# A transformer layer over images and text: an odd image's first pixel refill and two GpSimd subtractions change their place in the order

**Trace summary.** One profiled execution on the slowest core, in us unless ns is written; L12 is line 12 of the kernel. 1 busy time (PEld: TensorE's weight loads), 2 busy tenths in 40 slices (PEclk: granted clock), 3 DMA queues, 4 the chain that ended last, 5 costly groups with the idle time before them and its releaser, 6 DMA issues.

```text
span 1646.1 us, 40257 instructions
## 1 busy us (share of the span) xinstructions
PE 1553.8 (94%) x11985; PEld 1508.5 (92%) x11985; DVE 1153.8 (70%) x3047; ACT 945.8 (57%) x2717; POOL 814.3 (49%) x1588
## 2 busy tenths in 40 slices
PE   5699999999999999999999999999999999999996
PEld 4599999999999999999999999999999999999986
DVE  3576777777677777676777676777767777777663
ACT  3465565666556566565656556566555656656552
POOL 1254545554545554455464454555454455445453
PEclk9799999999999999999999999999999999999997
DMA  5110212111021211112111011211112121111000
GB/s 165 44 45 21 55 40 59 47 46 39 22 58 47 57 43 44 29 40 59 47 48 50 20 48 46 59 48 45 36 25 59 47 56 44 42 31 41 29 18 15
DMA packets 44159, 74.78 MB, mean 45 GB/s; under 512 B 7060, under 2 KB 41176, under 8 KB 41432
## 3 DMA queue, kind: packets, MB, share of 16 engines
q1 hardware_dynamic: 44120, 74.28, 17.1%
HBM read 47.85 MB, written 17.89 MB: 40 GB/s over the span
## 4 chain that ended last, share of the span: by engine, by line
PE 74%; DVE 8%; issue 8%; POOL 7%; ACT 2%; DMA 1%; POOLq 0%; DVEq 0%; SPq 0%; ACTq 0%
PE attention L618 12%; PE attention L619 11%; PE attention L620 11%; PE feed_forward L756 10%; PE feed_forward L757 9%; PE transposing L623 8%; PE feed_forward L788 5%; PE feed_forward L791 5%; PE transposing L642 3%; POOL rstd L475 2%; DVE bn L1306 1%; POOL hid_T_lo L535 1%; POOL one_over_norm L531 1%; DVE patches_T_lo L1236 1%; DVE feed_forward_parts L1356 1%
## 5 line engine op out<-in xcount | busy, mean ns | idle before, releaser
L535 POOL TENSOR_TENSOR hid_T_lo<-feed_forward_parts,hid_T_hi 128x256 fp32r<-128x256 f32 (+1 forms) x384 | 306.4, 808 | 99.6 <-ACT hid_T_hi L993 99.6
L788 PE MATMUL feed_forward<-w_down_T_hi,hid_T_hi 128*128 128x256 f32 (+1 forms) x864 | 216.8, 290 | 14.7 <-POOL hid_T_lo L535 14.7
L1356 DVE TENSOR_TENSOR feed_forward_parts<-feed_forward_parts,feed_forward 128x256 f32<-128x256 f32 (+1 forms) x384 | 165.1, 430 | 93.4 <-PE feed_forward L757 80.2
L756 PE MATMUL feed_forward<-z_T_hi,w_up_T_hi 128*128 128x256 f32 (+1 forms) x768 | 225.8, 312 | 1.5 <-DVE feed_forward_parts L1348 0.9
L1348 DVE SCALAR_TENSOR_TENSOR feed_forward_parts<-feed_forward_parts,feed_forward 128x256 f32<-128x256 f32 (+1 forms) x384 | 167.1, 435 | 85.3 <-ACT feed_forward_parts L1070 81.3
L756 PE MATMUL feed_forward<-z_T_hi,w_gate_T_hi 128*128 128x256 f32 (+1 forms) x768 | 218.5, 303 | 1.1 <-DVE z_T_lo L1236 1.1
L470 POOL TENSOR_TENSOR minus_mean<-mean_var,minus_one 128x2 f32<-128x2 f32 (+1 forms) x128 | 25.1, 196 | 379.5 <-DVE mean_var L1316 249.1
L993 ACT ACTIVATE hid_T_hi<-feed_forward_parts 128x256 fp32r<-128x256 f32 (+1 forms) x384 | 164.5, 428 | 83.7 <-DVE feed_forward_parts L1356 83.5
L791 PE MATMUL feed_forward<-w_down_T_hi,hid_T_lo 128*128 128x256 f32 (+1 forms) x864 | 211.8, 284 | 0.0
L757 PE MATMUL feed_forward<-z_T_lo,w_up_T_hi 128*128 128x256 f32 (+1 forms) x768 | 208.1, 290 | 0.0
L757 PE MATMUL feed_forward<-z_T_lo,w_gate_T_hi 128*128 128x256 f32 (+1 forms) x768 | 207.8, 289 | 0.0
(11 more groups left out here) (153 smaller groups left out, 4819.9 us busy)
## 6 DMA issues: line engine op xcount, KB each, us to landing
raw_pixels<-in_x SPq DMA_DIRECT2D x32, 1176.0 KB
out_h<-result SPq DMA_DIRECT2D x64, 256.0 KB, 2.1
x_rem_stacked<-x_split_rem_hi SPq DMA_DIRECT2D x128, 32.0 KB, 1.9
h<-in_txt SPq DMA_DIRECT2D x64, 60.0 KB, 1.7
x_rem_stacked<-x_split_rem_lo SPq DMA_DIRECT2D x64, 32.0 KB, 2.3
h_rem_next<-in_txt SPq DMA_DIRECT2D x64, 17.0 KB
result<-x_norm_rem_next SPq DMA_DIRECT2D x16, 68.0 KB
h_rem<-h_rem_next SPq DMA_DIRECT2D x16, 68.0 KB
```

Source lines behind the costliest of these rows:

```text
L535: nc.gpsimd.tensor_tensor(hidT[1][:, c, 0:ff_cols], hid[HID(m_par, c)][:, 0:ff_cols], hidT[0][:, c, 0:ff_cols].bitcast(F32), ALU.subtract) ...
L756: nc.tensor.matmul(dst, weights[0], right[0], start=start, stop=False)
L788: nc.tensor.matmul(dst, hi, wdT[0][:, c, :], start=c == 0, stop=False)
L1356: nc.vector.tensor_tensor(hid[HID(m_par, c)][:, 0:ff_cols], ga[c % 2][:, 0:ff_cols], fb[(2 * c + 1) % 3][:, 0:ff_cols], ALU.mult).then_inc ...
```

**Timings so far.**

| What | Value |
| --- | --- |
| Median of three runs | 1647.8 us |
| Profiled execution: its own time, its span | 1647.89 us, 1646.1 us |
| TensorE matmul busy | 1553.8 us (94%) |
| VectorE busy | 1153.8 us (70%) |
| ScalarE busy | 945.8 us (57%) |
| GpSimd busy | 814.3 us (49%) |
| Chain that ended last, share by engine | PE 74%, DVE 8%, issue 8%, POOL 7%, ACT 2%, DMA 1% |

**Computes.**

```python
h = patches(x) @ W_embed + b_embed + pos_embed        # 64 x 196 x 256
h = concatenate([h, txt], axis=1)                     # 64 x 273 x 256
...
def _L0_attn_ref(x, Wq, Wk, Wv):                      # x = layernorm(h)
    q, k, v = x @ Wq.T, x @ Wk.T, x @ Wv.T
    attn = softmax(q @ k.T)
    y = attn @ v + x
    return y / norm(y)
...
def _L0_ffn_ref(x, w_gate, w_up, w_down):             # x = layernorm(h), hidden 768
    return (silu(x @ wg.T) * (x @ wu.T)) @ wd.T
...
h = h + attn_block
h = h + ffn_block
```

**Modification.** Three reorderings; no instruction is added or removed. In odd images TensorE transposes refill 0 ahead of the first attended product, in place of between the first and the second, and VectorE subtracts for refill 0 ahead of both attended sums, in place of behind them. In every fourth image GpSimd computes the feed-forward low part 3 ahead of the inverse norm. In even images GpSimd computes the feed-forward low parts 4 and 5 ahead of the low part of x's first tile.

```diff
@@ GpSimd, odd_slot @@
                 gather_u_rem(n, s.j)
+                if s.last_j:
+                    low(3)
                 inverse_norm(n, s.last_j, s.quad)
-                low(3)
+                if not s.last_j:
+                    low(3)
                 low(4)
                 low(5)
@@ GpSimd, even_slot @@
                 low(3)
-                if s.ahead:
-                    x_lo(n + 1, s.m_par, 0)
                 low(4)
                 low(5)
+                if s.ahead:
+                    x_lo(n + 1, s.m_par, 0)
                 inverse_std_and_shift(1, n, False, 0)
@@ TensorE, odd_slot @@
                 ups(3)
-                attend(n, 0)
                 fills(0)
-                attend(n, 1)
+                for t in range(T):
+                    attend(n, t)
                 gates(4)
@@ VectorE, odd_slot @@
                 gates(3)
+                fills(0)
                 add_attended(n, s.j, s.par, 0)
                 ups(3)
                 add_attended(n, s.j, s.par, 1)
-                fills(0)
                 gates(4)
```

More of the change, by code:

```diff
@@ L600, in even_slot @@
                 low(3)
+                low(4)
+                low(5)
                 if s.ahead:
                     x_lo(n + 1, s.m_par, 0)
-                low(4)
-                low(5)
                 inverse_std_and_shift(1, n, False, 0)
```

**Forecast.** TensorE, busy for 94% of the span, was taken to bound the kernel. From 1647.8 us, 4 us for ordinary odd images and 3 us for fourth images came off, giving 1641 us, between 1632 and 1648.5.

**Outcome.** The edit saved 0.84% of the run time.

The changed kernel takes 1635.42 us (median of four runs, 1634.26 to 1637.10), against 1647.80 us before. It is 12.4 us faster; 6.8 us had been forecast, and the time lies inside the forecast range. The ratio on record is 0.9916, with a 95% interval of 0.9903 to 0.9929; that of these two medians is 0.9925.

What follows compares the result with a forecast made beforehand.

Steps and rivals of the forecast that it cites:

- Ordinary odd images: Odd images without remainder work: token low parts and next projection gain VectorE's up-product waits, 0.25 us each, 4 us for 16.
- the fifth gate: VectorE in odd images: waits for ScalarE behind both squares, so it was to start where it did before.
- the first sum's slip: VectorE in odd images: the refill's 0.58 us low part, waiting for ScalarE, delays the first attended sum by 0.2 us.
- VectorE's waits for up-products: VectorE in ordinary odd images: the only gain for token low parts and the next projection, estimated 0.25 us.
- TensorE's second wait: TensorE ahead of the second token transposition: 12.3 us for the refill's low part, to go as that lies 1 us earlier.
- filled first wait: TensorE ahead of the first attended product: 8.5 us for low parts of weighed sums, to be filled by the refill's transpositions.
- Fourth images: Images finishing the remainders: one GpSimd low part fewer beside VectorE's adds; both moves give 0.2 us, 16 times, 3 us.
- more waiting at the remainder rows: TensorE in fourth images: its gain becomes waiting, since the end hangs on the remainder's sum, inverse norm and normalisation.
- Even images: GpSimd's swap of low parts there lies off TensorE's path and brings nothing.
- The other side: Late refill low part holds back the first attended sum 0.3 us in 31 odd images; near 1653 us, slower chance 0.12.

**Why the prediction was too small.**

The direction and both places were right: the main cause of the 12.4 us is that the first refill's transpositions now fill a wait of TensorE in the odd images, and the second cause is that GpSimd no longer runs beside VectorE's second add of the normalised sum in every fourth image, in which the remainders of four images are finished. (A refill is a part of the next pixels' transposition; ScalarE writes its high part, VectorE subtracts to get the low part.) Run alone, the refill move took the kernel from 1647.53 to 1639.86 us (ratio 0.9951), and GpSimd's third low part ahead of the inverse norm, alone, to 1646.06 us (0.9989). What failed were sizes, and the paths that they were worked out from.

- **Ordinary odd images: an estimated 0.25 us each, 4 us in all for 16. Measured 0.38 us; 15 of the 16 gave it, 5.9 us in all.** The prediction held that the fifth gate, behind both squares on ScalarE, would start where it did. It started 0.15 us earlier. The step that failed was to count the order of the refill on VectorE only: on ScalarE its high part had stood in front of the first square (it ran at 879.11, the square at 879.57 of the trace before); with the refill earlier it is out of the way, so the first sum's slip of 0.19 us did no harm, and the second sum, 0.14 us earlier, took the second square and the tanh along. VectorE's waits for up-products, which had been put at 0.25 us, gave 0.20 us more: the next projection came 0.35 us earlier.
- **VectorE's half mattered little.** The prediction had TensorE's second wait, for the refill's low part, go because VectorE subtracts earlier. With VectorE's subtraction put back behind both sums and TensorE's refill first, the kernel took 1637.58 us; ordinary odd images still took 22.97 us (22.92 with both halves, 23.30 before), and fourth images 25.15 us (25.28 with both). Compared with that run the whole change has 6.3 us less waiting for the refill's low part, but 4.0 us more for the gate ahead of up-products and 3.0 us more for GpSimd's copy ahead of the remainder's attended product. Only the filled first wait was a real gain.
- **Fourth images: an estimated 0.2 us from both moves, 3 us in all. Measured 0.34 us; 15 of the 16 gave it, 5.1 us in all.** The refill move alone shortened them by 0.18 us, the third low part alone by 0.16 us. The prediction named the right mechanism, one GpSimd subtraction fewer beside VectorE's adds, but added the two gains up too low, because it took TensorE's gain to turn into more waiting at the remainder rows. That wait did not grow (10.4 us before, 10.0 us after). What ended a fourth image was VectorE, which works from the first add to the low parts of the next projection without a pause: its second such low part started 25.13 us into the image before and 24.79 us after, and TensorE's next score product stood 0.06 us behind its end both times. The add takes 0.47 us with GpSimd idle, 0.63 us when a subtraction is ending beside it and 0.95 us when one has just begun. With GpSimd held back until both adds were done, the first add, too, took 0.48 us and the kernel 1628.02 us.
- **Even images: nothing, as forecast.** They took 22.38 and 26.48 us, 22.39 and 26.51 us before. There the change only moved the slow add: in image 0 of four the first add fell from 1.02 to 0.48 us and the second rose from 0.70 to 0.89 us.
- **The other side, a first sum that slips by 0.3 us and holds back the chain, did not come.** It slipped by 0.19 us, but ScalarE's first square, the next link, began 0.05 us earlier than before. Its price of 1653 us was not worked out either: 0.3 us in 31 images would be 9.3 us, not 5 us.

The images together gave 11.4 us, from the first image's first score product to the last image's. The profiled executions differ by 13.6 us; 2.4 us of that lie behind the last image's start, where TensorE's granted clock differed, and the start took 0.2 us longer. Of the 12.4 us between the medians, then, about 1 us is not shown to come from the reorderings.

The Trainium skill, on its page "SBUF — State Buffer", section "Who interferes with whom", states that a VectorE instruction with two SBUF inputs contends with a GpSimd instruction that reads SBUF, and that the order of issue decides which one is blocked. The traces here agree: the add reads two SBUF tensors, GpSimd's subtraction had started 0.07 us ahead of it, and the add took 0.95 us beside it and 0.48 us without it. The add grew by 0.47 us while 0.66 us of the subtraction were left, so the traces do not show that it stood still for all of that time.

**What to carry to other kernels.**

A wait of the bound engine is best filled with work that is ready; to see what the move sets off, follow the moved work on every engine that touches it, since its high part on ScalarE had been in the way of the critical chain while VectorE's part was nearly indifferent. A wait that is gone from the list is not a gain: 19.1 us of waits went here, and 7.0 us returned under other names. Where an operation's mean differs between places that do the same work (0.47, 0.63 and 0.95 us for one add), look at what the other engine runs beside it, and move that into its idle time.

**What the runs showed of the hardware that was not expected.**

The last image and the feed-forward behind it, from 1594.7 us before and from 1583.5 us after to the end, do the same matrix products; the windows of both kernels (length; busy time and instructions of each engine, then the granted clock as a share of 2.4 GHz, the DMA share and GB/s):

```profile
1594.70:1646.10 51.40, 37.60 (x227) 34.30 (x225) 22.75 (x53) 15.32 (x45) 14.40 (x22) 0.81 0.05 18
```

```profile
1583.50:1632.50 49.00, 34.17 (x227) 31.18 (x225) 22.51 (x53) 15.20 (x45) 14.06 (x22) 0.91 0.05 18
```

TensorE was busy for 37.60 and 34.17 us there, and for a part of the stretch its clock was at the lower of its two levels, 1.2 GHz: before the change the granted clock was 1.00 from 1594.7 to 1612.8 us, with TensorE busy for 15.38 of 18.1 us, and 0.50 from 1613.0 to 1626.5 us. With a mean granted clock of 0.81 the stretch took 51.4 us, with 0.91 it took 49.0 us; with the refill move alone it was 0.81 and 51.5 us. So this stretch differs by up to 2.5 us between executions, with the clock that they happen to be granted, a fifth of what this change brought; the image-to-image times of the images before it are the better measure. Why the clock differs between them stays open.
